# Edge convolutions of a four-layer graph network: turns of three quads, deeper rings, gathers issued further ahead

## The diff under test

The convolutions turn by three quads (six pairs) in place of two, by a loop helper of their own that leaves the last, partial turn outside the loop. Quad buffers (`features`, `target_row`, `from_index`, `to_index`, `attr`, `hid`) go from two to three, `rows` and `slot` from four pairs to six (twelve tiles each). GpSimd issues the gather of pair n+4 ahead of the scatter of pair n-1, where it was pair n+2, and it starts with four pairs gathered. SyncE loads a quad's data when three quads earlier are done, and its source indices two quads ahead. VectorE's wait on scatters goes from four pairs back to six. The numbers of the instructions for a pair, the work in them, the ring of two of `out`, and the wait of a scatter for the one before stay. The diff, with the parts that only renumber left out:

```diff
@@ -517,6 +517,16 @@
             tile_turns(pe, step)
 
 
+def conv_turns(eng, body):
+
+    last = -(-QUADS // 3) - 1
+    body(0)
+    with eng.Fori(1, last - 1) as i:
+        body(i)
+    body(last - 1)
+    body(last)
+
+
 def edge_conv(nc, w, dram, layer, table, acc, width):
 
     conv = CONVS[layer]
@@ -528,13 +538,13 @@
         sb = lambda name, shape, dt=F32: ctx.enter_context(nc.sbuf_tensor("s_" + pre + name, shape, dt))
         pb = lambda name: ctx.enter_context(nc.psum_tensor(pre + name, [P, 512], F32))
 
-        features = sb("features", [nf, 2, QUAD])
-        target_row = sb("target_row", [P, 2, QUAD], I32)
-        from_index = sb("from_index", [P, 2, 4], I32)
-        to_index = sb("to_index", [P, 2, 4], I32)
-        attr = sb("attr", [P, 2, 4, 4])
-        rows = sb("rows", [P, 4, 2, D])
-        hid = sb("hid", [hidden, 2, QUAD])
+        features = sb("features", [nf, 3, QUAD])
+        target_row = sb("target_row", [P, 3, QUAD], I32)
+        from_index = sb("from_index", [P, 3, 4], I32)
+        to_index = sb("to_index", [P, 3, 4], I32)
+        attr = sb("attr", [P, 3, 4, 4])
+        rows = sb("rows", [P, 6, 2, D])
+        hid = sb("hid", [hidden, 3, QUAD])
         pw = sb("pw", [P, 2, 2, 2, NS])
         vw = sb("vw", [P, 2, 2, 3, NV])
...
         move = sb("move", [P, 2, 2])
-        slot = sb("slot", [P, 4, 2], I32)
+        slot = sb("slot", [P, 6, 2], I32)
         zt = sb("zt", [P, 2, 3, 2 * P])
...
 
-        loaded = [sem(f"loaded{c}") for c in range(2)]
-        gathered = [sem(f"gathered{j}") for j in range(4)]
+        loaded = [sem(f"loaded{c}") for c in range(3)]
+        gathered = [sem(f"gathered{j}") for j in range(6)]
...
@@ -572,10 +582,10 @@
             sp.sem_clear(range(min(spent), max(spent) + 1))
 
             def load_from_index(i, c):
-                if isinstance(i, int) and 2 * i + c >= QUADS:
-                    return
-                c, i = c % 2, i + c // 2
-                q = 2 * i + c
+                if isinstance(i, int) and 3 * i + c >= QUADS:
+                    return
+                c, i = c % 3, i + c // 3
+                q = 3 * i + c
                 need(sp, index_loaded, 16 * q)
                 sp.nop(nofuse=True)
                 for j in (2 * c, 2 * c + 1):
@@ -584,29 +594,32 @@
                 sp.dma_start(from_index[:, c, :], dram["from1"][bass.ds(q * P, P), :]).then_inc(index_loaded, 16)
 
             def turn(i):
-                for c in range(2):
-                    q = 2 * i + c
-                    need(sp, pair_done, 2 * q - 2)
+                for c in range(3):
+                    q = 3 * i + c
+                    if isinstance(q, int) and q >= QUADS:
+                        return
+                    need(sp, pair_done, 2 * q - 4)
                     sp.nop(nofuse=True)
-                    need(sp, hid_ready, q - 1)
+                    need(sp, hid_ready, q - 2)
                     sp.nop(nofuse=True)
                     sp.dma_start(target_row[:, c, :], dram["dst_row"][bass.ds(q, 1), :].to_broadcast([P, QUAD])).then_inc(loaded[c], 16)
                     sp.dma_start(to_index[:, c, :], dram["to1"][bass.ds(q * P, P), :]).then_inc(loaded[c], 16)
                     sp.dma_start(attr[:, c, :, :].rearrange("p t k -> p (t k)"), dram["attr4"][bass.ds(q * P, P), :]).then_inc(loaded[c], 16)
                     sp.dma_start(features[:, c, :], dram[f"features{nf}"][:, bass.ds(q * QUAD, QUAD)]).then_inc(loaded[c], 16)
-                    load_from_index(i, c + 1)
+                    load_from_index(i, c + 2)
             load_from_index(0, 0)
-            turns(sp, turn)
+            load_from_index(0, 1)
+            conv_turns(sp, turn)
 
         @block.gpsimd
         def _(pool):
             def gather(i, j):
-                if isinstance(i, int) and 4 * i + j >= PAIRS:
-                    return
-                j, i = j % 4, i + j // 4
+                if isinstance(i, int) and 6 * i + j >= PAIRS:
+                    return
+                j, i = j % 6, i + j // 6
                 c, r = j // 2, j % 2
-                need(pool, pair_done, 4 * i + j - 3)
-                pool.wait_ge(index_loaded, 16 * (2 * i + c + 1))
+                need(pool, pair_done, 6 * i + j - 5)
+                pool.wait_ge(index_loaded, 16 * (3 * i + c + 1))
                 for t in range(2):
                     pool.nop(nofuse=True)
                     pool.indirect_dma_start(rows[:, j, t, :], None, table,
@@ -614,45 +627,46 @@
                                             ).then_inc(gathered[j], 16)
 
             def scatter(i, j):
-                if isinstance(i, int) and 4 * i + j < 0:
-                    return
-                need(pool, scattered, 32 * (4 * i + j))
-                pool.wait_ge(rows_ready, 4 * i + j + 1)
+                if isinstance(i, int) and not 0 <= 6 * i + j < PAIRS:
+                    return
+                need(pool, scattered, 32 * (6 * i + j))
+                pool.wait_ge(rows_ready, 6 * i + j + 1)
                 for t in range(2):
                     pool.nop(nofuse=True)
-                    pool.indirect_dma_start(acc, bass.IndirectOffsetOnAxis(ap=slot[:, j % 4, t:t + 1], axis=0),
+                    pool.indirect_dma_start(acc, bass.IndirectOffsetOnAxis(ap=slot[:, j % 6, t:t + 1], axis=0),
                                             out[:, j % 2, t, :], None, compute_op=ALU.add).then_inc(scattered, 16)
 
             def turn(i):
-                for j in range(4):
-                    gather(i, j + 2)
+                for j in range(6):
+                    gather(i, j + 4)
                     scatter(i, j - 1)
-            gather(0, 0)
-            gather(0, 1)
-            turns(pool, turn)
-            scatter(TURNS - 1, 3)
+            for j in range(4):
+                gather(0, j)
+            conv_turns(pool, turn)
             pool.wait_ge(scattered, 32 * PAIRS)
 
         @block.scalar
         def _(act):
             def silu(i, c):
-                if isinstance(i, int) and 2 * i + c >= QUADS:
-                    return
-                c, i = c % 2, i + c // 2
-                q = 2 * i + c
-                need(act, w_ready, 2 * q - 2)
...
@@ -682,12 +695,14 @@
 
             def pair(i, j):
                 c, r, s = j // 2, j % 2, j % 2
-                n = 4 * i + j
+                n = 6 * i + j
+                if isinstance(n, int) and n >= PAIRS:
+                    return
                 chain.start(n)
                 dve.wait_ge(loaded[c], 64 * (i + 1))
                 need(dve, pair_done, n)
                 need(dve, z_ready, n - 1)
-                need(dve, scattered, 32 * (n - 3))
+                need(dve, scattered, 32 * (n - 5))
                 mine = to_index[:, c, 2 * r:2 * r + 2]
```

More of the change, by code:

```diff
@@ L638, in silu @@
             def silu(i, c):
-                if isinstance(i, int) and 2 * i + c >= QUADS:
+                if isinstance(i, int) and 3 * i + c >= QUADS:
                     return
-                c, i = c % 2, i + c // 2
-                q = 2 * i + c
-                need(act, w_ready, 2 * q - 2)
+                c, i = c % 3, i + c // 3
+                q = 3 * i + c
+                need(act, w_ready, 2 * q - 4)
                 act.wait_ge(hid_ready, q + 1)
@@ L647, in copy_z @@
             def copy_z(i, j):
-                n = 4 * i + j
+                n = 6 * i + j
+                if isinstance(i, int) and n >= PAIRS:
+                    return
                 need(act, out_ready, n - 1)
@@ L653, in copy_out @@
             def copy_out(i, j):
-                n = 4 * i + j
-                if isinstance(i, int) and n < 0:
+                n = 6 * i + j
+                if isinstance(i, int) and not 0 <= n < PAIRS:
                     return
@@ L675, in _ @@
             silu(0, 0)
-            turns(act, turn)
-            copy_out(TURNS - 1, 3)
+            conv_turns(act, turn)
         @block.vector
@@ L736, in turn @@
             def turn(i):
-                for j in range(4):
+                for j in range(6):
                     pair(i, j)
-            turns(dve, turn)
+            conv_turns(dve, turn)
         @block.tensor
@@ L752, in edge_weights @@
             def edge_weights(i, j):
-                if isinstance(i, int) and 4 * i + j >= PAIRS:
+                if isinstance(i, int) and 6 * i + j >= PAIRS:
                     return
-                j, i = j % 4, i + j // 4
+                j, i = j % 6, i + j // 6
                 c, r = j // 2, j % 2
-                need(pe, pair_done, 4 * i + j - 1)
-                pe.wait_ge(silu_done, 2 * i + c + 1)
+                need(pe, pair_done, 6 * i + j - 1)
+                pe.wait_ge(silu_done, 3 * i + c + 1)
                 for t in range(2):
@@ L764, in sums @@
             def sums(i, j):
-                n, s = 4 * i + j, j % 2
+                n, s = 6 * i + j, j % 2
+                if isinstance(n, int) and n >= PAIRS:
+                    return
```

(3 more changed lines are left out.)

## What the kernel has to compute

```python
# layers 1, 2 (layer 3 the same with a mean in place of the sum and a factor of its own)
h  = silu(edge_features @ W_fc1 / sqrt(NEF))       # hidden 100 or 64
w  = h @ W_fc2 / sqrt(RN)                          # 192 weights for each edge
e0, e1 = h0[edge_src], h1[edge_src]                # gather rows of the transformed nodes
m0a = w0 * e0 * y0                                 # y0, y1: the edge's 4 attributes
m0b = w3 * einsum('eui,ei->eu', e1, y1) / sqrt(3)
m1a = (w1 * e0)[:, :, None] * y1[:, None, :]
m1b = w2[:, :, None] * (e1 * y0[:, :, None])
ns = segment_sum(concat([m0a, m0b]), edge_dst, N)  # scatter with add
nv = segment_sum(concat([m1a, m1b]), edge_dst, N)
o0, o1 = ns @ W_l2_0, nv @ W_l2_1                  # scaled
x = layernorm(x + c_s * self_connection(x) + c_x * (o0, o1))
```

## Where the time went without the edit

| what | value |
|---|---|
| time, median of 3 runs | 7550.93 us (7548.31 to 7551.61) |
| profiled execution, its own time | 7546.85 us |
| its span | 7545.2 us |
| busy, share of the span | PE 84%, PEld 71%, DVE 68%, POOL 61%, ACT 48% |
| granted TensorE clock, mean | 0.917 of full speed |
| the window from 3150 to 3350 us, in the first convolution | POOL busy 163.12 us of 200, PE 164.87, DVE 134.75, ACT 53.35 |
| the window from 4950 to 5150 us, in the second convolution | POOL 162.29, PE 174.59, DVE 95.56, ACT 55.04 |
| first gather issue of the first convolution | at 2510.12 us |
| last scatter issue of the first convolution | at 3817.55 us |

### One profiled run, no edit

The page is one execution under the profiler, slowest core; times in us unless marked ns, Lnnn a source line. Parts: engine busy times, 40 slices in busy tenths (PEclk is TensorE's granted clock), DMA queues, the critical chain, the costliest instruction groups (busy, mean ns, idle before and its releaser), DMA issues. The chain is left out here.

```text
span 7545.2 us, 170049 instructions
## 1 busy us (share of the span) xinstructions
PE 6340.4 (84%) x41862; PEld 5322.0 (71%) x41862; DVE 5154.7 (68%) x18665; ACT 3598.7 (48%) x10102; POOL 4634.5 (61%) x3930
## 2 busy tenths in 40 slices
PE   8999999999979888888889888888889888888800
PEld 7788888888868766666678667666778667676700
DVE  4699999999978666666678544444478544444479
ACT  2577777777768422222268422222268322222255
POOL 2466656656522688888832588888832578888821
PEclk9999999999999899998999998999899998898855
DMA  7533333333367444444467544444467444444477
GB/s 259 143 70 73 71 71 71 71 72 71 73 193 256 116 73 72 72 74 72 72 186 254 129 74 74 75 75 73 76 198 256 117 74 74 75 74 75 74 247 272
DMA packets 693121, 866.71 MB, mean 115 GB/s; under 512 B 241146, under 2 KB 481502, under 8 KB 693046
## 3 DMA queue, kind: packets, MB, share of 16 engines
q0 software_dynamic: 363776, 514.66, 34.3%
q1 hardware_dynamic: 328982, 350.86, 16.0%
q10 hardware_dynamic: 288, 0.33, 0.0%
HBM read 446.67 MB, written 418.76 MB: 115 GB/s over the span
## 5 line engine op out<-in xcount | busy, mean ns | idle before, releaser
L770 PE MATMUL c_p_z<-s_c_same_b,s_c_mid 128*128 128x256 f32 x3528 | 1307.8, 458 | 347.7 <-DVE s_c_mid L734 344.2
L623 POOL DMA_INDIRECT base<-s_c_out,s_c_slot x784 | 1288.2, 1643 | 277.8 <-issue 236.3
L651 ACT COPY s_c_zt<-c_p_z 128x768 f32<-128x768 f32 x588 | 470.1, 799 | 2024.8 <-PE c_p_z L771 2024.8
L612 POOL DMA_INDIRECT s_c_rows<-table,s_c_from_index x1176 | 1184.4, 1007 | 373.8 <-issue 353.3
L289 POOL DMA_INDIRECT base<-a_out,a_slot x392 | 647.7, 1652 | 627.1 <-PE a_p_xd L471 459.3
L783 PE MATMUL c_p_out<-w_c_out,s_c_zt 128*128 128x160 f32 (+3 forms) x7056 | 1000.4, 294 | 2.3 <-ACT s_c_out L662 1.7
L770 PEld LDWEIGHTS c_p_z<-s_c_same_b,s_c_mid 128*128 128x128 f32 x3528 | 626.5, 222 | 516.2 <-DVE s_c_mid L734 471.7
L783 PEld LDWEIGHTS c_p_out<-w_c_out,s_c_zt 128*128 128x128 f32 x7056 | 963.0, 204 | 2.9 <-ACT s_c_out L662 2.0
L334 ACT ACTIVATE a_prod<-a_tb,a_attr 128x160 f32<-128x160 f32 x3136 | 938.9, 418 | 16.0 <-PE a_tb L456 15.7
L771 PEld LDWEIGHTS c_p_z<-s_c_same_a,s_c_mid 128*128 128x128 f32 x3528 | 793.4, 225 | 144.6
L1188 PE MATMUL n_p_o<-w_node_a,s_n_xta 128*128 128x256 f32 x2352 | 781.2, 414 | 43.7 <-ACT s_n_tout L1050 35.9
(11 more groups left out here) (146 smaller groups left out, 15388.5 us busy)
## 6 DMA issues: line engine op xcount, KB each, us to landing
s_n_src<-base SPq DMA_DIRECT2D x392, 320.0 KB, 3.2
base<-s_n_bout POOLq DMA_DIRECT2D x294, 320.0 KB, 2.5
table<-s_n_tout POOLq DMA_DIRECT2D x294, 320.0 KB, 3.3
s_c_target_row<-dst_row SPq DMA_DIRECT2D x294, 256.0 KB, 3.0
acc<-w_zeros SPq DMA_DIRECT2D x49, 648.0 KB
s_n_agg<-acc SPq DMA_DIRECT2D x98, 324.0 KB, 3.5
f_src<-x_segments SPq DMA_DIRECT2D x98, 320.0 KB, 4.0
base<-f_bout POOLq DMA_DIRECT2D x98, 320.0 KB, 3.9
```

Source lines behind the costliest of these rows:

```text
L612: pool.indirect_dma_start(rows[:, j, t, :], None, table, bass.IndirectOffsetOnAxis(ap=from_index[:, c, 2 * r + t:2 * r + t + 1], axis=0)). ...
L623: pool.indirect_dma_start(acc, bass.IndirectOffsetOnAxis(ap=slot[:, j % 4, t:t + 1], axis=0), out[:, j % 2, t, :], None, compute_op=ALU.ad ...
L651: nc.scalar.copy(zt[:, j % 2, :, :].rearrange("p k e -> p (k e)"), p_z[j % 2][:, 0:6 * P]).then_inc(z_copied, 1)
L770: nc.tensor.matmul(z, mid[:, s, 1, k, :], same_b[:, s, :], start=True, stop=False)
```

## Expected

The prediction took GpSimd's issue of indirect DMAs to bound the convolutions. Gains at the stage ends gave 7550.9 - 3 = 7548 us; the likeliest case was put at 7546 us, with a range of 7522 to 7574 us.

## On the chip

New time over old: 1.0273, so slower.

The changed kernel takes 7756.81 us (7754.15 to 7763.14) against 7551.27 us for the kernel before in the same runs: the ratio is 1.0273, 95% interval [1.0257, 1.0289]. It is slower, by about 205 us. Its profiled execution has a span of 7752.5 us.

The account below looks back on a forecast made before the run.

Parts of the forecast that it names:

- GpSimd's issue sets the pace, 6.5 us for a pair: Convolutions, steady state: two scatters, two gathers and their issue take 6.5 us a pair, about 3,830 us over three convolutions.
- It removes nothing from the path: Middle of a stage: the change keeps all GpSimd's indirect DMA instructions, so nothing is gained there.
- The strongest way to the other side: VectorE's work lies beside both scatters, each of 588 pairs costs 0.05 us more: 7577 us; chance of slower 0.20.
- VectorE's waits end, and are worth nothing: First convolution: the deeper ring ends VectorE's 294 us wait for landed scatters, but VectorE has slack either way.
- VectorE's phase against the scatters: A freed VectorE may disturb scatters less (1.75 us beside its work, 1.55 nearly done): likeliest 7546 in place of 7548 us.
- The ends of a stage, 1 us each: Two more pairs of gathers fit GpSimd's 8.30 us starting idle; two last pairs gain about 0.5 us each, 3 us in all.
- The tail: End of a stage: without gathers between scatters, the last two pairs start 5.99 us apart, against 6.5 us with gathers.

## Review

### Why the prediction was wrong

**Main cause.** The change lets SyncE issue each quad's loads earlier, and they then come in front of a scatter on which the pace depends. With three buffers for a quad's data, SyncE's wait for VectorE is met long before, so the 256 KB of target rows go out 0.7 us behind the landing of a gather. That is 1.1 us before the end of the issue of a pair's second scatter; before the change it was 0.3 to 0.4 us after it. The scatter lands 2.9 us after its issue in place of 1.8, the next scatter has to wait for it, and GpSimd sits idle for 1.1 us in place of 0.3. This happens once in each quad: pairs with a load take 7.3 us, where they took 6.5. Putting back this one wait of SyncE, with all other parts of the change kept, brought the time to 7577.2 us, a ratio of 1.0049 where the whole change has 1.0273. With the load of the target rows cut from 256 KB to 2 KB in the second and third convolution, at the same place, the ratio was 1.0079. One more load of 256 KB for each quad, put into the kernel before 1.4 us ahead of the end of that issue, with nothing of the change, made it 1.0362 times as long; put 2.5 us behind it, 1.0032.

**GpSimd's issue sets the pace, 6.5 us for a pair.** This was right for the kernel before and still is for the pairs without a load, at 6.45 to 6.49 us. But it was taken as the only limit. The chain of scatters is a second one, hardly shorter: two issues of 1.6 us, 0.3 us between them, 1.8 us until the landing is seen, and 0.8 us until GpSimd starts again, 6.1 us in all. The gathers between the scatters hid it. The prediction had it in hand: it read 5.99 us for the distance of the last two pairs of a stage, where no gathers lie between, and didn't set it against the 6.5 us of a pair. With gathers only 0.4 us of slack are left, so a landing 1.1 us late must show, with about 0.7 us in the period; 0.7 to 0.8 was measured.

**"It removes nothing from the path", so it changes nothing in the middle of a stage.** This is the step that failed. The prediction put the term for the middle of a stage at nothing; it measured 0.7 to 0.8 us in each of the 294 pairs with a load, about 230 us. The list of instructions on the path was complete and stayed the same, but the time at which other engines' DMAs start was not looked at. The change moved SyncE's loads, which are on no path, into the 1.8 us in which a scatter is on its way. The strongest way to the other side was put at 7577 us and to another mechanism, VectorE's work beside the scatters; the mechanism that acted wasn't among the ways considered.

**VectorE's waits end, and are worth nothing.** The worth was judged rightly, the size wasn't: the waits shrank and didn't end. Over the whole execution those for landed scatters fell from 870 to 460 us and those for gathered rows from 841 to 419 us, and VectorE waited 922 us for TensorE's edge weights instead (9 us before). The most prominent new wait, 871 us of ScalarE's for landed scatters between 2600 and 3760 us, in the first convolution, is back pressure: with a ring of three for the scattered tiles it was 887 us and the ratio 1.0265.

**VectorE's phase against the scatters.** The direction was right and the size small. The first scatter's issue in the first convolution fell from 1.78 us (pairs without a load) and 1.75 us (with one) to 1.63 and 1.64, and the period of pairs without a load from 6.63 to 6.49 us. Over 98 pairs of each kind the issue alone is worth about 25 us. This can be part of why the first convolution lost 53 us and the others 73 and 79. That VectorE's work beside a scatter is what lengthens its issue was argued; no run separates it.

**The ends of a stage, 1 us each.** The tail was as read: without gathers, pairs start 5.9 to 6.1 us apart in the changed kernel. At the start the prediction fitted two more pairs of gathers into GpSimd's 8.30 us of idle time at no cost. The idle time fell only to 5.53 us, and the first scatter of the first convolution came 20.7 us after the first gather, before 18.4. At 2 us a stage neither matters.

**How the profile misleads here.** It gives ScalarE's copy as the releaser of most late scatters. Copy and scatter wait for the same landing, the copy starts 0.8 us sooner and so ends just before the scatter starts. With a third buffer the copies ran a pair further ahead and the time stayed at 1.0265 times that of the kernel before, which tells the two apart. The program says it too: a copy that waits for the landing of pair n is that of pair n+2, and the scatter that starts next is that of pair n+1.

**Two queues on the same DMA engines.** In the Trainium skill, the page "DMA: Bandwidth & Descriptors", in "Issuing engines are not separate DMA queues", says that DMAs started by SyncE, ScalarE and GpSimd end up on the same 16 DMA engines and interleave there. The traces agree: a load on SyncE's queue delays a scatter on GpSimd's by 1.1 us. The same page of the Trainium skill, in "Queues, rings and completion order", says that a DMA engine takes its queues in turn, packet by packet. By that rule a load issued just behind a scatter should also take a share of its time. The traces show little of it: at an offset of +0.3 to +0.4 us the landing is seen after 1.8 us in the first two convolutions and after 2.15 us in the third, and after 1.8 to 1.9 us with no load beside it. No run here separates what the engines had in hand at that moment.

**What stays open.** With SyncE's wait put back 0.49% is left, 33 us. Its trace shows where it lies, in the issue of the gathers (1220.4 us in all, before 1184.4), but not why some of them take 1.3 to 1.4 us. That a load is free 0.3 us after the end of the scatter's issue and costs most 0.4 us before it is measured, not explained, and so is the higher cost of an early load in the third convolution of the kernel before.

### What to carry to other kernels

Deeper buffers don't only take waits away, they let transfers start earlier; ask of each one what it will then run beside. Where a chain of dependent DMAs is nearly as long as the pace that hides it (6.1 against 6.5 us here), write down its slack, and treat every large load that can move into its flight as on the path. A buffer wait that looks like a restriction can be what keeps the loads out of the way. If it goes, put an explicit wait in its place, and read from the trace where that lands the load: SyncE's old wait for VectorE brought 1.0049, while holding VectorE itself back to its old distance moved the loads of the first convolution to the worst place and brought 1.0355.

### What the runs showed of the hardware that was not expected

The delay that one 256 KB load lays on a scatter depends sharply on when it is issued, by the start of the load against the end of the second scatter's issue (pairs of the kernels before and after and of the three runs on the changed kernel with the whole load; all values in us):

| offset, us | -3.0 | -2.4 | -1.9 | -1.7 to -0.8 | -0.4 | +0.3 | +2.0 |
|---|---|---|---|---|---|---|---|
| landing seen after, us | 1.8 to 1.9 | 2.3 to 2.5 | 2.5 | 2.8 to 3.1 | 3.5 | 1.8 (2.15 in the third convolution) | 1.9 |

These are medians of groups of pairs; near -2 us single pairs reach 3.9 us. The delay grows as the load comes nearer to the end of the scatter's issue, up to about 1.6 us, and is gone 0.7 us later. It is not the offset alone: with a second large load close behind, in the kernel before with the early load, about -1.4 us gave 2.9 to 3.0 us in two convolutions and 3.6 us in the third. The kernel before worked at +0.3 to +0.4 us, close beside the edge: one pair in each of its convolutions fell at -0.4 us and took 8.2 to 8.3 us, with 1.7 to 1.9 us of idle time on GpSimd.
